# Starting ScalarE's decay factors one turn earlier in the expert loop of a perceiver block

## The chip, the cores and the metric

The kernel runs on one core of a Trainium2 chip (trn2). The time is the device time of one execution in microseconds (us). The engines are named as in the profile: PE (TensorE, matrix products; PEld its weight loads), ACT (ScalarE, activation functions and copies out of PSUM), DVE (VectorE, elementwise work and scans), POOL (GpSimd) and SP (SyncE, which issues most transfers). Each engine runs its own list of instructions in order; engines wait for each other at semaphores.

## The reference, cut to what matters

Sixteen sequences of 64 tokens with 512 features pass one block: cross attention to a context, a selective scan (a state-space layer), and a mixture of 16 experts of which each token takes 4.

```python
x = x + xattn(layernorm(x), ctx, ctx, Wq, bq, Wk, bk, Wv, bv)
x = x + ssm(layernorm(x), x_proj_w, dt_proj_w, dt_proj_b, A_log, D, B_proj_w, C_proj_w, conv_w, conv_b, out_proj_w)
x = x + moe(layernorm(x), gate_weight, e_bias, gate_proj, up_proj, down_proj)

def step(h, inp):                       # inside ssm, over 64 time steps, 1024 channels, 16 states
    x_t, dt, B_t, C_t = inp
    A_disc = jnp.exp(dt[:, :, None] * A[None])
    h = A_disc * h + dt[:, :, None] * B_t[:, None, :] * x_t[:, :, None]
    y_t = jnp.einsum('bds,bs->bd', h, C_t) + D[None, :] * x_t
    return (h, y_t)

act = jax.nn.silu(g) * u                # inside moe, g and u are the gate and up products of an expert
```

What matters here: for each of the 16 states there is a factor `A_disc` (the "decay"), and it is needed before that state's scan over time.

## The kernel before, in words

The 16 sequences go in 4 groups of 4 (256 tokens each). Groups 0 to 2 pass attention, scan and routing in an overlapped fashion; then the expert part follows in two waves. Wave 0 holds the tokens of groups 0 to 2 (39 blocks of 128 rows, each of one expert), wave 1 those of group 3 (23 blocks). While wave 0 is computed, the scan of group 3 runs beside it: this is the stage from about 955 to 1150 us of the trace.

The expert loop exists once on each engine, over the same turn number j, from -2 to 39 in wave 0. In turn j:

- PE does block_x_t(j+2) (L735, four transposes), gate_up(j+1) (L745, 8 matmuls), down(j-1) (L766, 4 matmuls) and hidden_t(j) (L754, two transposes).
- ACT does block_x_t(j+2) (L1048, a copy that gate_up(j+2) needs), gate_tanh(j+1) (L1052, needs gate_up(j+1), and DVE's hidden(j+1) needs it), keep_y(j-1) (L1058) and hidden_t(j) (L1062, a copy that down(j) needs). Last in the turn come the decays, if there are any.
- DVE does hidden(j+1) (L1388 and L1389), and behind it the scan parts that belong to turn j.
- SP issues the loads of the expert weights (three buffers), of the blocks of rows (three buffers) and of the scan's B and C rows (two buffers).

The scan of one state has four parts on DVE, each one instruction over 128x2048 elements: part 0 (L1241) input times B, part 1 (L1244) the scan itself, part 2 (L1247) times C, part 3 (L1251) adding to y_acc. Group 3 has states 0 and 1 done before the loop. The function `scan_parts(j)` gives the parts of turn j for states 2 to 15: two parts a turn from turn -1 to turn 28, one alone in turns 6, 13, 21 and 28. So part 1 is the last part of its turn for states 2 to 5 (turns -1, 1, 3, 5), 9 to 12 (turns 14, 16, 18, 20), 14 and 15 (turns 25 and 27), and the first of its turn for states 6 to 8 and 13 (turns 8, 10, 12, 23).

Each state's decay is eight ACT instructions (L998, 128x256 each) that write one of two buffers: state s+2 uses the buffer of state s. So `scan_decay` waits for `scan_rd`, which part 1 of state s raises, before it writes the decay of s+2. States 2 and 3 have theirs before the loop; states 4 to 15 get them inside it. For them ACT's loop looks into `scan_parts(j - 1)`, the parts of the turn before its own, and issues the decay of s+2 where it finds part 1 of s. SP's loop uses `scan_parts(j - 1)` in the same way for the loads of B and C.

When the last part is done (turn 28), PE computes the output projection of group 3 (L724) in turn 29, and normalisation, routing and dispatch of group 3 follow inside the loop's last turns.

Of the kernel before, what the change touches and what calls it, by code (L numbers as in the profile page):

```python
# [113 lines left out]
def scan_parts(q):  # L114

    n0 = 2 * SCAN_PARTS
    return [(n // SCAN_PARTS, n % SCAN_PARTS) for n in range(n0, NS * SCAN_PARTS)
            if (n - n0) * (BLOCKS[0] + 1 - REST) // (NS * SCAN_PARTS - n0) - 1 == q]
# [27 lines left out]
def perceiver_block(nc, x, ctx_t, ctx_n, wq_t, wk_w, wv_t, xp_t, dt_t, bc_t, ow_t, gate_t,  # L146
                    eg_t, eu_t, ed_t, params, bc_dram, out):
    with ExitStack() as es:
# [663 lines left out]
        def _(act):  # L812
# [13 lines left out]
            def norm_std(n, var=mv_, std=rstd, first=0):  # L826
                norms.n += 1
                act.wait_ge(var_rdy, norms.n)
                v = var[:, :].rearrange("p (n k) -> p n k", k=2)
                act.activation(std[:, first:first + n], v[:, first:first + n, 1], ACT.Sqrt, bias=epsc[:, 0:1])\  # L830
                   .then_inc(std_rdy, 1)
# [8 lines left out]
            def ffn_logits(c):  # L840

                n = NTS[c]
                norm_copy(ffn_xT(c), n)
                act.wait_ge(a_free, ja.n)
                act.nop().then_inc(fxt_rdy, 1)
                b = job_a()
                if c:
                    act.wait_ge(mask_rdy, c)
                act.activation(lgs[:, 0:n * E], b[:, 0:n * E], ACT.Exp, scale=-1.0).then_inc(a_free, 1)
                act.wait_ge(a_free, ja.n)  # L850
                act.nop().then_inc(lg_rdy, 1)

            def positions(c):

                n = NTS[c]
                b = job_a()
                if c:
                    act.wait_ge(slot_rdy, c)
                act.activation(pos[:, 0:n * E], b[:, 0:n * E], ACT.Copy).then_inc(a_free, 1)
                act.wait_ge(a_free, ja.n)  # L860
                act.nop().then_inc(pos_rdy, 1)
                if c == WAVES[WAVE_OF[c]][-1]:
                    b = job_a()
                    if WAVE_OF[c]:
                        act.wait_ge(tab_rdy, WAVE_OF[c])
                    act.activation(cnt[:, :], b[:, 0:E], ACT.Copy).then_inc(a_free, 1)
                    act.wait_ge(a_free, ja.n)
                    act.nop().then_inc(cnt_rdy, 1)
# [119 lines left out]
            def scan_decay(g, j, first=0, end=NBK):  # L988

                n = g * NS + j  # L990
                gt = GTS[g]
                if j == 0 and first == 0:
                    act.wait_ge(dl_rdy, g + 1)
                if n >= 2 and first == 0:
                    act.wait_ge(scan_rd, n - 1)
                for k in range(first, end):
                    c = C_A + k * NS + j
                    ins = act.activation(dA[n % 2][:, k * gt:(k + 1) * gt], dlt[g][:, k, :], ACT.Exp,  # L998
                                         scale=par[:, c:c + 1])
                if end == NBK:  # L1000
                    ins.then_inc(da_rdy, 1)
# [44 lines left out]
            def block_x_t(q):  # L1046
                act.wait_ge(xt_full, q + 1)
                act.activation(xbT[q % 2].rearrange("p c t -> p (c t)"), bank[q % 2][:, :], ACT.Copy).then_inc(xt_rdy, 1)  # L1048

            def gate_tanh(q):  # L1050
                act.wait_ge(gu_full, q + 1)
                act.activation(hid[q % 2], bank[2 + q % 2][:, 0:I], ACT.Tanh, scale=0.5).then_inc(th_rdy, 1)  # L1052

            def keep_y(q):
                act.wait_ge(y_full, q + 1)
                if q >= NX:
                    act.wait_ge(yb_out[q % NX], 16 * (q // NX))
                act.activation(yb[q % NX], bank[4 + q % 2][:, :], ACT.Copy).then_inc(y_rdy, 1)  # L1058

            def hidden_t(q):  # L1060
                b = job_a()
                act.activation(hidT[q % 2].rearrange("p c t -> p (c t)"), b[:, 0:I], ACT.Copy).then_inc(a_free, 1)  # L1062

            def experts(w):
                q0, n = BLOCK0[w], BLOCKS[w]
                for j in range(-2, n + 1):
                    if j + 2 < n:
                        block_x_t(q0 + j + 2)
                    if 0 <= j + 1 < n:
                        gate_tanh(q0 + j + 1)  # L1070
                    if 0 <= j - 1:
                        keep_y(q0 + j - 1)
                    if 0 <= j < n:
                        hidden_t(q0 + j)
                    if w == 0 and j == OUT_STEP:
                        norm_std(NTS[NGR - 1])
                    if w == 0 and j == OUT_STEP + 1:
                        ffn_logits(NGR - 1)
                    if w == 0 and j == OUT_STEP + 3:
                        positions(NGR - 1)  # L1080
                    if w == 0:
                        for state, part in scan_parts(j - 1):
                            if part == 1 and state + 2 < NS:
                                scan_decay(NGR - 1, state + 2)

# [26 lines left out]
            positions(NGR - 2)  # L1112
            scan_decay(NGR - 1, 3)
            experts(0)
            experts(1)


# [486 lines left out]
```

## Time and profile before

| | us |
|---|---|
| median of 3 runs (lowest to highest) | 1391.52 (1389.0 to 1396.4) |
| profiled execution, its own time | 1391.52 |
| span of that execution, first to last instruction | 1389.8 |

| engine | busy us | share of the span |
|---|---|---|
| PE | 1067.9 | 77% |
| DVE | 990.1 | 71% |
| ACT | 610.4 | 44% |
| POOL | 126.6 | 9% |

The busy shares are means over stages that differ. The chain that ended last is DVE for 43% of the span, PE for 37% and transfers for 9%. How to read the rows below: a row of the order in time gives start, length, engine, line, instruction, what it writes and reads, how many were merged (x8), and in brackets how long the engine was idle before it and whom it waited for. A row of groups gives count, busy us, mean ns of one, and the idle time in front of the group with its releaser.

### The profile page before, as it was taken

Reading aid. Unit: us, or ns where it says so; the run is one execution under the profiler, and the core shown is the slowest. Engines: PE = TensorE matmul, PEld = TensorE weight load, DVE = VectorE, ACT = ScalarE, POOL = GpSimd, SP = SyncE. Lnnn points to the kernel's source line nnn. Section 1 sums busy time; section 2 is a strip of 40 time slices with the busy share of each in tenths; the row PEclk is TensorE's granted clock in tenths of the full one; section 3 lists DMA queues with packets and bytes.
Section 4 is the critical chain, followed back from the end, with each engine's and each line's share of the span. In section 5 each row is a group of like instructions: output and inputs, shape, how many; then the busy total and the mean of one; then the engine's idle time right before and its main releaser. Section 6 shows DMA issues by size and latency. Waiting matters only on the chain.

```text
span 1389.8 us, 12665 instructions
## 1 busy us (share of the span) xinstructions
PE 1067.9 (77%) x3996; PEld 693.3 (50%) x3996; DVE 990.1 (71%) x934; ACT 610.4 (44%) x1350; POOL 126.6 (9%) x113
## 2 busy tenths in 40 slices
PE   6996754866597569769657776935999999989993
PEld 4774633645374346547435554632445454545451
DVE  1201399877989999997899998885999994313312
ACT  4442564434275545526645553632554532223221
POOL 0010002211000023000003300012000000223102
PEclk9998987777798788779978978956999999999997
DMA  7346005999310044330004414018899994999994
GB/s 269 106 147 262 17 16 195 403 396 346 136 36 8 17 128 146 97 139 14 15 18 128 151 38 145 8 40 291 317 355 366 356 363 144 367 342 406 409 402 122
DMA packets 114033, 266.15 MB, mean 192 GB/s; under 512 B 10160, under 2 KB 43056, under 8 KB 113968
## 3 DMA queue, kind: packets, MB, share of 16 engines
q1 hardware_dynamic: 98096, 207.16, 42.8%
q0 software_dynamic: 15872, 58.20, 10.8%
q8 instruction: 32, 0.52, 0.2%
q14 instruction: 33, 0.27, 0.1%
HBM read 197.03 MB, written 68.29 MB: 191 GB/s over the span
## 4 chain that ended last, share of the span: by engine, by line
DVE 43%; PE 37%; DMA 9%; ACT 6%; issue 3%; POOL 1%; SPq 0%; POOLq 0%; DVEq 0%; ACTq 0%
DVE state L1244 14%; PE bank L745 10%; DVE state L1241 7%; DVE y_acc L1251 7%; PE bank L713 7%; DVE state L1247 6%; PE bank L766 5%; PE bank L640 4%; DMA ctx<-in_ctx_t 4%; PE bank L663 3%; DMA queries_ctx<-in_dt_t 2%; ACT decay L998 2%; PE bank L735 1%; DMA bc_bcast<-bc_scratch 1%; PE bank L641 1%
## 5 line engine op out<-in xcount | busy, mean ns | idle before, releaser
L1244 DVE TENSOR_TENSOR_SCAN state<-decay,state 128x2048 f32<-128x2048 f32 x64 | 282.9, 4420 | 13.2 <-ACT decay L998 12.2
L745 PE MATMUL bank<-expert_w,block_x_t 128*128 128x512 f32 x496 | 228.6, 604 | 10.0 <-ACT block_x_t L1048 10.0
L640 PE MATMUL bank<-ctx,queries_ctx 128*128 128x256 f32 x512 | 153.9, 453 | 43.2 <-ACT queries_ctx L887 22.8
L640 PEld LDWEIGHTS bank<-ctx,queries_ctx 128*128 128x128 f32 x512 | 110.3, 227 | 76.7 <-ACT queries_ctx L887 25.0
L1251 DVE TENSOR_TENSOR y_acc<-y_acc,state 128x2048 f32<-128x2048 f32 x64 | 146.6, 2291 | 1.9
L663 PE MATMUL bank<-probs,ctx 128*128 128x256 f32 x512 | 133.5, 419 | 18.2 <-ACT probs L922 13.8
L1247 DVE TENSOR_TENSOR state<-state,bc_bcast 128x2048 f32<-128x2048 f32 x64 | 146.1, 2283 | 1.1
L745 PEld LDWEIGHTS bank<-expert_w,block_x_t 128*128 128x128 f32 x496 | 91.8, 195 | 103.9 <-issue 91.8
L998 ACT ACTIVATE decay<-delta_odd,params 128x256 f32<-128x256 f32 x256 | 106.3, 497 | 80.9 <-DVE state L1244 71.3
L1534 POOL DMA_INDIRECT dispatched<-ffn_x,slot x32 | 65.6, 2050 | 814.7 <-DVE slot L1333 806.2
L998 ACT ACTIVATE decay<-delta_even,params 128x256 f32<-128x256 f32 x256 | 107.0, 499 | 71.6 <-DVE state L1244 63.0
L1388 DVE SCALAR_TENSOR_TENSOR hidden<-hidden,bank 128x256 f32<-128x256 f32 x62 | 26.1, 421 | 147.4 <-ACT hidden L1052 135.7
L663 PEld LDWEIGHTS bank<-probs,ctx 128*128 128x128 f32 x512 | 104.8, 210 | 44.4 <-ACT probs L922 15.9
L766 PE MATMUL bank<-expert_w,hidden_t 128*128 128x512 f32 x248 | 117.0, 594 | 2.9 <-ACT hidden_t L1062 2.9
L713 PE MATMUL bank<-normed_t,queries_ctx 128*128 128x256 f32 x512 | 114.8, 387 | 4.8 <-DMA queries_ctx<-in_dt_t 3.6
L713 PEld LDWEIGHTS bank<-normed_t,queries_ctx 128*128 128x128 f32 x512 | 98.5, 194 | 22.8 <-DMA queries_ctx<-in_dt_t 6.3
L1241 DVE TENSOR_TENSOR state<-u_even,bc_bcast 128x2048 f32<-128x2048 f32 x32 | 73.3, 2292 | 20.6 <-DMA bc_bcast<-bc_scratch 19.5
L1052 ACT ACTIVATE hidden<-bank 128x256 f32<-128x256 f32 x62 | 23.6, 380 | 139.3 <-PE bank L745 134.5
L766 PEld LDWEIGHTS bank<-expert_w,hidden_t 128*128 128x128 f32 x248 | 46.8, 190 | 61.1 <-issue 57.4
L915 ACT ACTIVATE queries_ctx<-bank 128x512 f32<-128x512 f32 x64 | 36.2, 587 | 87.9 <-PE bank L663 87.9
L1241 DVE TENSOR_TENSOR state<-u_odd,bc_bcast 128x2048 f32<-128x2048 f32 x32 | 73.3, 2290 | 1.2 <-DMA bc_bcast<-bc_scratch 0.2
L1058 ACT ACTIVATE block_y<-bank 128x512 f32<-128x512 f32 x62 | 36.9, 595 | 72.1 <-PE bank L766 69.5
(184 smaller groups left out, 1284.9 us busy)
## 6 DMA issues: line engine op xcount, KB each, us to landing
dispatched<-ffn_x POOLq DMA_DIRECT2D x38, 1024.0 KB, 16.7
expert_w<-in_eg_t SPq DMA_DIRECT2D x62, 512.0 KB
expert_w<-in_eu_t SPq DMA_DIRECT2D x62, 512.0 KB
expert_w<-in_ed_t SPq DMA_DIRECT2D x62, 512.0 KB
ctx<-in_ctx_t SPq DMA_DIRECT2D x32, 512.0 KB, 7.1
ctx<-in_ctx_n SPq DMA_DIRECT2D x32, 512.0 KB, 4.1
bc_bcast<-bc_scratch SPq DMA_DIRECT2D x64, 256.0 KB, 5.3
block_x<-dispatched SPq DMA_DIRECT2D x62, 256.0 KB
```

The lines of the kernel that those rows point to most:

```text
L640: pe.matmul(o, QT[g][:, k, c, qb * P:(qb + 1) * P], ctxT[n % 2][:, c, :], start=(c == 0), stop=False)
L663: mm = pe.matmul(b[:, cc * Q:(cc + 1) * Q], ctxN[n % 2][:, j, c * P:(c + 1) * P], probT[n % 2][:, j, :], start=(j == 0), stop=(j == KC - 1))
L713: mm = pe.matmul(b[:, kk * gt:(kk + 1) * gt], w[:, c, (k + kk) * P:(k + kk + 1) * P], xT[g][:, c, :], start=(c == 0), stop=(c == DC - 1))
L745: mm = pe.matmul(o, xbT[q % 2][:, c, :], w_gu[q % NW][:, :, c, :], start=(c == 0), stop=(c == DC - 1))
L766: mm = pe.matmul(bank[4 + q % 2][:, :], hidT[q % 2][:, c, :], w_dn[q % NW][:, c, :], start=(c == 0), stop=(c == IC - 1))
L998: ins = act.activation(dA[n % 2][:, k * gt:(k + 1) * gt], dlt[g][:, k, :], ACT.Exp, scale=par[:, c:c + 1])
L1058: act.activation(yb[q % NX], bank[4 + q % 2][:, :], ACT.Copy).then_inc(y_rdy, 1)
L1241: step(dve.tensor_tensor(h3, u[g], bs, ALU.mult))
L1244: dve.tensor_tensor_scan(h, dA[n % 2][:, 0:sw], h, 0.0, ALU.mult, ALU.add).then_inc(scan_rd, 1)
L1247: step(dve.tensor_tensor(h3, h3, cs, ALU.mult))
L1251: dve.tensor_tensor(acc_[:, 0:sw], acc_[:, 0:sw], h, ALU.add).then_inc(step_done, 1)
L1534: pool.indirect_dma_start(xd[WAVE_OF[c]], bass.IndirectOffsetOnAxis(slot[:, i:i + 1].bitcast(U32), 0), fx[:, t, :], None).then_inc(dispatc ...
```

## The change

One argument in ACT's loop: the decays are looked up in the parts of the loop's own turn, no longer in those of the turn before.

```diff
@@ -1079,7 +1079,7 @@
                     if w == 0 and j == OUT_STEP + 3:
                         positions(NGR - 1)
                     if w == 0:
-                        for state, part in scan_parts(j - 1):
+                        for state, part in scan_parts(j):
                             if part == 1 and state + 2 < NS:
                                 scan_decay(NGR - 1, state + 2)
```

The instructions of PE, DVE, SP and POOL stay in their order. On ACT the twelve decays move ahead by one turn, that is past block_x_t, gate_tanh, keep_y and hidden_t of one turn. First ACT's queue of before in turns 3 and 4, around the decay of state 6. The numbers behind the names are those of the buffers; hidden_0 is gate_tanh of an even block.

```order
L1048 ACTIVATE block_x_t_1<-bank1 128x512
L1052 ACTIVATE hidden_0<-bank2 128x256
L1058 ACTIVATE block_y_2<-bank4 128x512
L1062 ACTIVATE hidden_t_1<-bank6 128x256
L1048 ACTIVATE block_x_t_0<-bank0 128x512
L1052 ACTIVATE hidden_1<-bank3 128x256
L1058 ACTIVATE block_y_0<-bank5 128x512
L1062 ACTIVATE hidden_t_0<-bank7 128x256
L998 ACTIVATE decay<-delta_odd,params 128x256 x8
L1048 ACTIVATE block_x_t_1<-bank1 128x512
```

Turn 3 is the first four rows, turn 4 the next four, and the decay (8 instructions) closes turn 4, while the scan of state 4 that it needs is a part of turn 3. The last row belongs to turn 5. Now the same stretch of the changed program:

```order
L1048 ACTIVATE block_x_t_1<-bank1 128x512
L1052 ACTIVATE hidden_0<-bank2 128x256
L1058 ACTIVATE block_y_2<-bank4 128x512
L1062 ACTIVATE hidden_t_1<-bank6 128x256
L998 ACTIVATE decay<-delta_odd,params 128x256 x8
L1048 ACTIVATE block_x_t_0<-bank0 128x512
L1052 ACTIVATE hidden_1<-bank3 128x256
L1058 ACTIVATE block_y_0<-bank5 128x512
L1062 ACTIVATE hidden_t_0<-bank7 128x256
L1048 ACTIVATE block_x_t_1<-bank1 128x512
```

The decay closes turn 3, the turn whose parts hold the scan of state 4. Block_x_t of block 6, gate_tanh of block 5, the block_y copy and the hidden_t copy of turn 4 now stand behind it.

## Rows read from the trace of the kernel before

**Rows 1.** Stages: us, then busy (x) of PE, PEld, DVE, ACT, POOL; clock, DMA share, GB/s.

```profile
963.10:1150.00 186.90, 176.82 (x534) 89.52 (x533) 181.58 (x118) 89.84 (x216) 0.00 (x0) 1.00 0.95 349
...
1200.00:1370.00 170.00, 160.42 (x479) 81.06 (x477) 40.24 (x78) 48.04 (x109) 23.36 (x25) 0.99 0.94 367
```

**Rows 2.** Groups by line, 963 to 1150 us: count, busy, mean ns, idle before, releaser.

```profile
L745 PE MATMUL bank<-expert_w,block_x_t 128*128 128x512 f32 x240 | 108.8, 596 | 8.3 <-ACT block_x_t L1048 8.3
L1244 DVE TENSOR_TENSOR_SCAN state<-decay,state 128x2048 f32<-128x2048 f32 x14 | 61.9, 4421 | 0.3
...
L998 ACT ACTIVATE decay<-delta_odd,params 128x256 f32<-128x256 f32 x96 | 39.6, 496 | 24.7 <-DVE state L1244 24.6
...
L1388 DVE SCALAR_TENSOR_TENSOR hidden<-hidden,bank 128x256 f32<-128x256 f32 x31 | 13.0, 421 | 19.3 <-ACT hidden L1052 18.3
```

**Rows 3.** The page's costliest groups, whole span: the scan line.

```profile
L1244 DVE TENSOR_TENSOR_SCAN state<-decay,state 128x2048 f32<-128x2048 f32 x64 | 282.9, 4420 | 13.2 <-ACT decay L998 12.2
```

**Rows 4.** DVE in order of time: start, length, instruction, idle before.

```profile
976.12 0.42 DVE L1388 SCALAR_TENSOR_TENSOR hidden<-hidden,bank 128x256 f32<-128x256 f32 x1
...
983.68 0.42 DVE L1388 SCALAR_TENSOR_TENSOR hidden<-hidden,bank 128x256 f32<-128x256 f32 x1
...
989.12 0.42 DVE L1388 SCALAR_TENSOR_TENSOR hidden<-hidden,bank 128x256 f32<-128x256 f32 x1
...
1013.85 0.42 DVE L1388 SCALAR_TENSOR_TENSOR hidden<-hidden,bank 128x256 f32<-128x256 f32 x1 [1.07 <-ACT hidden L1052]
...
1024.53 2.29 DVE L1247 TENSOR_TENSOR state<-state,bc_bcast 128x2048 f32<-128x2048 f32 x1
1026.85 0.42 DVE L1388 SCALAR_TENSOR_TENSOR hidden<-hidden,bank 128x256 f32<-128x256 f32 x1
```

**Rows 5.** ACT in order of time.

```profile
970.68 3.30 ACT L998 ACTIVATE decay<-delta_odd,params 128x256 f32<-128x256 f32 x8 [3.49 <-DVE state L1244]
973.89 0.57 ACT L1048 ACTIVATE block_x_t<-bank 128x512 f32<-128x512 f32 x1
974.36 0.36 ACT L1052 ACTIVATE hidden<-bank 128x256 f32<-128x256 f32 x1
...
978.25 0.38 ACT L1052 ACTIVATE hidden<-bank 128x256 f32<-128x256 f32 x1 [2.29 <-PE bank L745]
...
1013.38 0.37 ACT L1052 ACTIVATE hidden<-bank 128x256 f32<-128x256 f32 x1
...
1025.61 3.29 ACT L998 ACTIVATE decay<-delta_odd,params 128x256 f32<-128x256 f32 x8
```

**Rows 6.** PE in order of time.

```profile
494.90 1.11 PE L651 MATMUL bank<-params,probs 128*128 128x128 f32 x4 [6.38 <-ACT probs L908]
...
974.51 3.70 PE L745 MATMUL bank<-expert_w,block_x_t 128*128 128x512 f32 x8 [1.45 <-ACT block_x_t L1048]
...
1019.50 3.60 PE L745 MATMUL bank<-expert_w,block_x_t 128*128 128x512 f32 x8
...
1025.36 3.60 PE L745 MATMUL bank<-expert_w,block_x_t 128*128 128x512 f32 x8
...
1149.17 1.10 PE L724 MATMUL bank<-out_w,y_acc 128*128 128x512 f32 x2 [1.74 <-issue]
...
1227.22 1.95 PE L735 MATMUL bank<-params,block_x 128*128 128x128 f32 x8 [3.09 <-issue]
```

**Rows 7.** Stretches in and after PE pauses, columns as in rows 1.

```profile
453.80:456.70 2.90, 0.00 (x0) 0.00 (x0) 2.72 (x9) 2.90 (x8) 0.00 (x0) 1.00 0.18 40
...
494.90:499.70 4.80, 4.80 (x13) 3.61 (x14) 4.73 (x3) 2.02 (x5) 0.00 (x0) 0.50 0.12 25
499.80:503.00 3.20, 3.20 (x13) 2.05 (x13) 3.20 (x2) 1.02 (x4) 0.00 (x0) 1.00 0.64 199
...
1227.30:1230.20 2.90, 2.90 (x10) 2.15 (x11) 0.00 (x0) 1.19 (x2) 0.00 (x0) 0.50 1.01 398
1230.40:1233.00 2.60, 2.60 (x7) 1.15 (x6) 0.00 (x0) 0.00 (x0) 0.00 (x0) 1.00 0.73 256
```

## The prediction

> **What bounds the kernel now.** The views were read in this order: busy time by stage, groups by line in the stage that the change touches, then the three engines in order of time, last the granted clock around pauses of PE. The edited loop runs while wave 0 of the experts is computed, 963 to 1150 us. There the reader is to see DVE busy 181.6 of 186.9 us and PE 176.8 of 186.9, at clock 1.00 [rows 1]: two engines close to full, DVE the fuller. After it, 1200 to 1370 us, DVE is busy a quarter of the time and PE 160 of 170 us [rows 1], so PE carries the end and nothing there can win back a delay handed to it.
>
> In order of time DVE's pattern repeats every two turns of the loop. Turn A is hidden, part 0, scan (part 1); turn B is hidden, part 2, part 3. From hidden to hidden A takes 983.68 - 976.12 = 7.56 us, B takes 989.12 - 983.68 = 5.44 us, 13.00 in all, without a pause [rows 4]. PE needs 1025.36 - 1019.50 = 5.86 us for a block, 11.72 for two [rows 6]. It has 1.28 us to spare per pair, which it shows as a wait for ACT's block_x_t (8.3 us in all) [rows 2]. So DVE sets the pace, by 1.3 us.
>
> DVE never waits for a decay here: 0.3 us idle before 14 scans [rows 2]. The 12.2 us before the scan line that the page shows [rows 3] belong to earlier stages, which the change leaves alone. ACT does wait for DVE, 24.6 us before the decays [rows 2], and in the trace a decay starts exactly where the scan ends, 970.68 [rows 5]. This wait costs nothing now: in the old order ACT has already served the next turn's tanh when it comes to it.
>
> **What moves.** Twelve decays (states 4 to 15, 8 instructions each: the 96 of [rows 2]). No instruction, transfer or wait is added; PE, DVE, SP and POOL keep their order. A decay for state s+2 needs the scan of s finished, since both use one of two buffers. The old place is a turn behind that scan, the new one in the same turn, ahead of block_x_t(j+3) and tanh(j+2). DVE's hidden(j+2), which comes right behind turn j's parts, waits for that tanh. The wait was there before; what is new is who stands in the queue behind it.
>
> **The price of one decay.** Let T be the end of the scan. ACT has finished the rest of turn j well before T, because DVE spends up to 7.56 us in the turn after its tanh. From a decay's start ACT needs 973.89 - 970.68 = 3.21 us to block_x_t and 974.36 - 970.68 = 3.68 to tanh [rows 5]; DVE's hidden starts 1013.85 - 1013.38 = 0.47 behind tanh's start [rows 4, 5]. So hidden(j+2) can start at T + 4.15. Before, it started at T.
> Where the scan closes its turn (turns -1, 1, 3, 5, 14, 16, 18, 20: eight) nothing covers this: 8 x 4.15 = 33.2 us.
> Where the scan opens its turn (turns 8, 10, 12, 23: four), part 2 stands behind it and covers 1026.85 - 1024.53 = 2.32 us [rows 4]: 4 x (4.15 - 2.32) = 7.3 us.
> Sum 40.5 us. What else could be late: tanh(j+3) needs gate_up(j+3), which needs block_x_t(j+3). PE starts it at T + 974.51 - 970.68 = T + 3.83, tanh follows 978.25 - 974.51 = 3.74 later, hidden 0.47 after that: T + 8.04 [rows 4 to 6]. DVE is free for it at T + 4.15 + 5.44 = T + 9.59. That is 1.55 us of slack, so at full clock PE stays hidden in the pairs. In the turns with one part alone (6 and 21, in each of which DVE waits 1.07 us for tanh today [rows 4]) DVE is free at T + 4.15 + (5.44 - 2.32) = T + 7.27 and waits 0.8, then about 0.4 once more because PE follows at 5.86: 0.1 each over today; the light turn 13 gets about 0.6 that it does not have now. Add 1: 41.5 us.
>
> **The clock.** The pair now takes 13.00 + 4.15 = 17.15 us and PE works 11.72 of it. As gate_up(j+3) waits for one copy, the missing 5.43 us come in one piece. What such a pause does to the clock is bounded from three places. One of 6.38 us [rows 6] leaves 0.50 over the next 4.8 us and 1.00 after it; one of 3.09 us [rows 6] leaves 0.50 over the next 3.0 and then 1.00; yet one of at least 2.9 us passed at 1.00 [rows 7]. 0.50 is the lower of the two levels, 1.2 against 2.4 GHz. 5.43 lies between the two pauses that were followed by it, so I take 3.9 us at half rate, the middle. PE loses half of that, 1.95 us. Six closing scans have 1.55 us of slack against it: 6 x 0.4 = 2.4. The two followed by a light turn have none: 2 x 1.95 = 3.9. The pauses at opening scans are shorter (13.00 + 1.83 - 11.72 = 3.1 us) and I charge nothing. Clock term 6.3 us; it is 0 if the clock holds and 6 x 0.85 + 2 x 2.4 = 10 at 4.8 us. PE is not overrun: 11.72 + 1.95 is far under 17.15.
> The Trainium skill, "TensorE: Matmul & The Clock Gate", section "What's actually happening", says that "the default state is throttled, and activity releases the throttle". By that rule every one of the long pauses is charged, as in my sum; by the stretch that passed at 1.00 alone the sum would stop at 41.5. No trace before shows PE pausing 5.4 us in this loop, so which holds is open until the run.
>
> **The end.** After the last part DVE hands y_acc to the out projection, for which PE waits 1.74 us today (to 1149.17) [rows 6]. Three turns before it nothing of the new order is left (the last moved decay is state 15's, in turn 23), but PE has fallen back with DVE, and the order from there on is unchanged. The delay passes to the end in full. Transfers: the DMA share is 0.95 in this stage [rows 1] and the same bytes get more time; fuller weight buffers hold three blocks at most and PE does not wait for weights now. I take 0, with 3 us as the most it could return.
>
> Total 41.5 + 6.3 = 47.8 us on an execution of 1391.52 us (span 1389.8 plus 1.7 around it), which is also the median of the runs: 1391.5 + 47.8 = 1439.3, forecast 1439.
>
> **Rivals.**
> 1. The clock holds (or PE catches up): 1391.5 + 41.5 = 1433. For: one pause passed at full clock, and the pauses here are surrounded by dense work. Against: both longer pauses in [rows 7]. Chance 0.15.
> 2. PE becomes the bound: at the low clock throughout, two blocks cost twice 11.72 = 23.4 us instead of 13.0, over the eight closing pairs 8 x 10.4 = 83, with 7.3 for the others about 1482. For: the chain gate_up, tanh, hidden has only 1.55 us of slack. Against: the clock came back within 4.8 us in both places, and 12 us of dense work lie between pauses. Chance 0.03; a part of it, 1450 to 1460, 0.05.
> 3. Not slower: early decays remove what delays block_x_t. PE waits 8.3 us for that copy now [rows 2], and it does so because a decay stands ahead of it. If ACT reached the decay only after the scan's end, the queue would never be blocked and PE would gain some of it; DVE, the fuller engine, has only 2 x 1.07 us of such idle time to give back, so the best is 1389 to 1391. It decides from the point at which ACT's rest of the turn ends later than T; ACT is through 3.49 us ahead of T at 970.68 even in the old order, a turn later [rows 5]. Only at 1025.61, with an opening scan, did ACT come after the scan (1024.53) [rows 4, 5]. Chance 0.03.
> 4. Half of it is hidden: DVE or PE run ahead somewhere and the delays overlap, or the later stages give some back: 1408 to 1425. For: PE had slack at opening scans. Against: DVE has none. Chance 0.06.
>
> **How the numbers follow.** Forecast 0.68. The range reaches from the clock holding, less the 3 us that buffers might return and 2 for unseen waits, to the 10 us bound of the clock and a little more for ACT's start-up: 1428 to 1452. That leaves out rivals 3, 4 and most of 2. A difference under 0.5% (7 us) could not be told from none here. Faster 0.01, same 0.03, slower 0.96.
>
> **What would show it.** Between 963 and about 1197 us: DVE's hidden idle for ACT's hidden 4.1 to 4.2 us before eight turns and 1.8 before four; the scan line still without a wait; ACT's decays each at the end of a scan, with ACT's wait for it at closing scans longer than the 3.5 us of today, by about 2; PE's gate_up waiting about 5.4 us for block_x_t, about once in 17.2 us; the granted clock of the stage under 1.00, near 0.9. Stages before 960 us are unchanged, and those from the out projection on are the same length. Wrong would be: decays that start after a scan's end with ACT idle for nothing, a stage grown by less than 30 us, or PE busy without pause in it.

## The result and the profile after

| | before | after |
|---|---|---|
| median of the runs (lowest to highest), us | 1390.26 (1388.53 to 1396.4) | 1435.61 (1433.49 to 1438.27) |
| profiled execution, its own time, us | 1391.52 | 1434.95 |
| span of that execution, us | 1389.8 | 1432.4 |

The ratio of the changed kernel to the one before is 1.0325, with a 95% interval of 1.0289 to 1.0362: 45 us slower. The same kernel, measured a second time (below), gave 1.035, 1.0316 to 1.0384.

The stage that the change touches is bounded here by the first hidden on DVE and the first matmul of group 3's output projection. First it in the trace of the kernel before (columns as in rows 1: length; busy time of PE, PEld, DVE, ACT, POOL; granted clock; DMA share; GB/s):

```profile
963.10:1149.17 186.07, 176.00 (x532) 89.06 (x531) 180.80 (x117) 89.77 (x216) 0.00 (x0) 1.00 0.95 349
```

And the same two events in the trace after:

```profile
959.60:1194.47 234.87, 193.36 (x532) 95.15 (x531) 180.87 (x117) 88.15 (x215) 0.00 (x0) 0.92 0.82 275
```

DVE's busy time is the same to 0.1 us, the stage is 234.9 - 186.1 = 48.8 us longer, and the mean clock fell from 1.00 to 0.92. Who waits now is in the groups by line over this stage of the kernel after; they answer to [rows 2]:

```profile
L745 PE MATMUL bank<-expert_w,block_x_t 128*128 128x512 f32 x240 | 125.7, 673 | 41.1 <-ACT block_x_t L1048 41.1
L1244 DVE TENSOR_TENSOR_SCAN state<-decay,state 128x2048 f32<-128x2048 f32 x14 | 61.9, 4422 | 0.3
...
L998 ACT ACTIVATE decay<-delta_odd,params 128x256 f32<-128x256 f32 x96 | 39.6, 495 | 61.6 <-DVE state L1244 61.6
...
L1388 DVE SCALAR_TENSOR_TENSOR hidden<-hidden,bank 128x256 f32<-128x256 f32 x31 | 13.0, 421 | 67.9 <-ACT hidden L1052 67.6
```

PE waits 41.1 us for block_x_t, where it waited 8.3, and each record of gate_up has grown from 596 to 673 ns. ACT waits 61.6 us for scans, before 24.6. DVE's hidden waits 67.6 us for ACT's tanh; 15.9 of it stand before the first block, 51.8 in the stage, where there were 2.1. The scan itself still waits for nothing (0.3): no decay came too late or was needed earlier. The page's row of the scan over the whole span, which answers to [rows 3], says the same of the other stages:

```profile
L1244 DVE TENSOR_TENSOR_SCAN state<-decay,state 128x2048 f32<-128x2048 f32 x64 | 282.9, 4420 | 13.0 <-ACT decay L998 12.0
```

The new pattern is best seen in order of time. DVE of the kernel after, rows in which something is waited for and one scan; the seven hidden rows open turns 0, 1, 4, 5, 6, 7 and 8:

```profile
971.36 0.42 DVE L1388 SCALAR_TENSOR_TENSOR hidden<-hidden,bank 128x256 f32<-128x256 f32 x1 [4.18 <-ACT hidden L1052]
...
978.19 0.42 DVE L1388 SCALAR_TENSOR_TENSOR hidden<-hidden,bank 128x256 f32<-128x256 f32 x1 [1.42 <-ACT hidden L1052]
...
998.62 4.42 DVE L1244 TENSOR_TENSOR_SCAN state<-decay,state 128x2048 f32<-128x2048 f32 x1
1007.22 0.42 DVE L1388 SCALAR_TENSOR_TENSOR hidden<-hidden,bank 128x256 f32<-128x256 f32 x1 [4.18 <-ACT hidden L1052]
...
1012.83 0.42 DVE L1388 SCALAR_TENSOR_TENSOR hidden<-hidden,bank 128x256 f32<-128x256 f32 x1 [0.20 <-ACT hidden L1052]
...
1024.55 0.42 DVE L1388 SCALAR_TENSOR_TENSOR hidden<-hidden,bank 128x256 f32<-128x256 f32 x1 [4.18 <-ACT hidden L1052]
...
1030.15 0.42 DVE L1388 SCALAR_TENSOR_TENSOR hidden<-hidden,bank 128x256 f32<-128x256 f32 x1 [2.53 <-ACT hidden L1052]
...
1036.01 0.42 DVE L1388 SCALAR_TENSOR_TENSOR hidden<-hidden,bank 128x256 f32<-128x256 f32 x1 [0.46 <-ACT hidden L1052]
```

The scan of state 4 ends at 998.62 + 4.42 = 1003.04, and hidden starts at 1007.22: 4.18 us. In [rows 4] a hidden behind such a closing scan starts without a gap (983.68). The turn after it opens with 0.20, the first such one with 1.42 (behind the longer pause at the start), and those behind light turn 6 with 2.53 and 0.46. Then two of the waits where the scan opens its turn, and the one behind light turn 13:

```profile
1060.24 0.42 DVE L1388 SCALAR_TENSOR_TENSOR hidden<-hidden,bank 128x256 f32<-128x256 f32 x1 [1.86 <-ACT hidden L1052]
...
1075.08 0.42 DVE L1388 SCALAR_TENSOR_TENSOR hidden<-hidden,bank 128x256 f32<-128x256 f32 x1 [1.86 <-ACT hidden L1052]
...
1080.68 0.42 DVE L1388 SCALAR_TENSOR_TENSOR hidden<-hidden,bank 128x256 f32<-128x256 f32 x1 [2.53 <-ACT hidden L1052]
```

ACT of the kernel after, between those rows, answers to [rows 5]:

```profile
1003.08 3.30 ACT L998 ACTIVATE decay<-delta_odd,params 128x256 f32<-128x256 f32 x8 [5.47 <-DVE state L1244]
1006.28 0.57 ACT L1048 ACTIVATE block_x_t<-bank 128x512 f32<-128x512 f32 x1
1006.76 0.36 ACT L1052 ACTIVATE hidden<-bank 128x256 f32<-128x256 f32 x1
...
1012.34 0.38 ACT L1052 ACTIVATE hidden<-bank 128x256 f32<-128x256 f32 x1 [3.99 <-PE bank L745]
```

ACT stands idle for 5.47 us with the decay at the head of its queue, starts it 0.04 us after the scan's end, and block_x_t and tanh follow 3.20 and 3.68 us later, just as they followed a decay before. What PE makes of it answers to [rows 6]:

```profile
1006.91 5.40 PE L745 MATMUL bank<-expert_w,block_x_t 128*128 128x512 f32 x8 [3.63 <-ACT block_x_t L1048]
1012.14 1.88 PE L766 MATMUL bank<-expert_w,hidden_t 128*128 128x512 f32 x4
```

gate_up waits 3.63 us for the copy, and then takes 1012.14 - 1006.91 = 5.23 us. With the clock held (an experiment below) it takes 3.54. The granted clock shows why. It is 0.98 over the first 0.8 us of gate_up; the two stretches behind that answer to [rows 7]:

```profile
1007.70:1011.00 3.30, 3.30 (x5) 1.35 (x4) 3.27 (x3) 0.66 (x2) 0.00 (x0) 0.50 0.76 274
1011.20:1024.60 13.40, 9.76 (x32) 5.12 (x31) 8.95 (x6) 5.45 (x14) 0.00 (x0) 1.00 0.82 237
```

For 3.3 us PE runs at the lower level, 1.2 GHz, then at 2.4 GHz until after the next pause.

### The profile page after: what moved, and what is told of

The parts are those of the page before. It is cut to its first block, busy times and chain, and to the rows that moved or that the text cites. A ratio compares the mean times of both kernels' runs of the same rounds, so it can differ in the third digit from the quotient of the medians.

```text
span 1432.4 us, 12665 instructions
## 1 busy us (share of the span) xinstructions
PE 1084.5 (76%) x3996; PEld 698.7 (49%) x3996; DVE 990.2 (69%) x934; ACT 610.1 (43%) x1350; POOL 127.2 (9%) x113
## 3 DMA queue, kind: packets, MB, share of 16 engines
q1 hardware_dynamic: 98096, 207.16, 42.6%
## 4 chain that ended last, share of the span: by engine, by line
DVE 41%; PE 38%; ACT 8%; DMA 8%; issue 3%; POOL 1%; SPq 0%; POOLq 0%; DVEq 0%; ACTq 0%
DVE state L1244 14%; PE bank L745 13%; DVE state L1241 7%; PE bank L713 6%; DVE y_acc L1251 6%; DVE state L1247 5%; PE bank L766 5%; ACT decay L998 4%; PE bank L640 3%; PE bank L663 3%; DMA queries_ctx<-in_dt_t 2%; DMA ctx<-in_ctx_t 2%; DMA bc_bcast<-bc_scratch 2%; PE bank L735 1%; PE bank L641 1%
## 5 line engine op out<-in xcount | busy, mean ns | idle before, releaser
L745 PE MATMUL bank<-expert_w,block_x_t 128*128 128x512 f32 x496 | 243.7, 638 | 43.5 <-ACT block_x_t L1048 43.5
L745 PEld LDWEIGHTS bank<-expert_w,block_x_t 128*128 128x128 f32 x496 | 96.7, 205 | 147.4 <-issue 101.1
L663 PE MATMUL bank<-probs,ctx 128*128 128x256 f32 x512 | 135.4, 424 | 18.8 <-ACT probs L922 14.4
```

Of the source, the lines that this page charges most:

```text
L663: mm = pe.matmul(b[:, cc * Q:(cc + 1) * Q], ctxN[n % 2][:, j, c * P:(c + 1) * P], probT[n % 2][:, j, :], start=(j == 0), stop=(j == KC - 1))
L745: mm = pe.matmul(o, xbT[q % 2][:, c, :], w_gu[q % NW][:, :, c, :], start=(c == 0), stop=(c == DC - 1))
```

## Experiments

Medians taken on different chips scatter by some us (those of the kernel before lie between 1386 and 1390), and so do the parts of an execution that no kernel here changes: over these profiles the first hidden falls between 959 and 967 us. So each experiment is given with its ratio to the kernel before on the same chip, and with the length of the stage in its profile, which repeats far better.

| kernel | median us | ratio to before (95% interval) | stage us | stage against before | DVE's hidden waits, us |
|---|---|---|---|---|---|
| before | 1390.26 | 1 | 186.1 | 0 | 2.1 |
| after | 1435.61 | 1.0325 (1.0289 to 1.0362) | 234.9 | +48.8 | 51.8 |
| closing scans only | 1431.62 | 1.0323 (1.0275 to 1.037) | 226.5 | +40.4 | 43.0 |
| opening scans only | 1402.21 | 1.0111 (1.0065 to 1.0157) | 197.4 | +11.3 | 12.3 |
| wait alone | 1403.57 | 1.0113 (1.0055 to 1.017) | 198.0 | +11.9 | 14.4 |
| half of each decay | 1417.41 | 1.0204 (1.0168 to 1.024) | 212.7 | +26.6 | 29.3 |
| clock held | 1431.22 | 1.0304 (1.0259 to 1.035) | 229.3 | +43.2 | 46.0 |
| a turn later | 1389.4 | 1.0009 (0.9982 to 1.0036) | 184.2 | -1.9 | 0 |
| third buffer | 1387.8 | 0.9984 (0.9955 to 1.0014) | 184.0 | -2.1 | 0 |

Theory: ACT's queue is blocked by a decay that waits for a scan of the same turn, and DVE then waits for the tanh behind it. Rivals: a price of the work itself wherever it stands, a fixed price per move, or the clock as the main cause. Of the run times alone, the ratios say enough for closing scans (at least 38 us over before, so not 30), the wait alone (at least 7.6, so not 2) and half of each decay (at most 33, so not 45). With opening scans alone the interval is 9 to 22 us and holds both expectations; there the stage decides.

**Which decays cost.** First the eight behind closing scans alone:

```diff
@@ -1081,5 +1081,8 @@
                     if w == 0:
-                        for state, part in scan_parts(j - 1):
-                            if part == 1 and state + 2 < NS:
-                                scan_decay(NGR - 1, state + 2)
+                        for q in (j - 1, j):
+                            parts = scan_parts(q)
+                            for i, (state, part) in enumerate(parts):
+                                closing = i == len(parts) - 1
+                                if part == 1 and state + 2 < NS and closing == (q == j):
+                                    scan_decay(NGR - 1, state + 2)
 
```

> Only the eight decays whose scan closes its turn move (states 4 to 7 and 11 to 14 of group 3); the four behind opening scans stay a turn behind. Theory (the queue of ACT is blocked: hidden can start only behind decay, block_x_t and tanh): eight waits of 4.18 us = 33.4, 2.4 more behind them and about 3.8 in light turns 6 and 21 where PE at the low clock is late, so 38 us over before (35 to 42), about 1428. Rival (every moved decay costs the same, 45/12 = 3.8 us): 30 us over before, 1420.

Then the four behind opening scans alone; the edit is the same but for the last comparison:

```diff
-                                if part == 1 and state + 2 < NS and closing == (q == j):
+                                if part == 1 and state + 2 < NS and closing == (q == j - 1):
```

> Only the four decays behind opening scans move (states 8, 9, 10 and 15). Theory: four waits of 1.86 us = 7.4 us, up to 2.5 more in light turn 13, so 7 to 10 us over before, 1398 to 1400; DVE's part 2 hides 2.3 us of each. Rival (every moved decay costs the same): 15 us, 1405.

Measured in the stage: +40.4 us for eight and +11.3 for four. The equal price (30 and 15) is out; its 3.8 us per decay lies under what a closing one costs (5.0) and over an opening one (2.8). The first is in its range of 35 to 42, the second is 1.3 over its range. Behind the closing scans of the first kernel DVE waits 4.18 us eight times, as in the changed one. In order of time on DVE of this second kernel:

```profile
1029.53 0.42 DVE L1391 SCALAR_TENSOR_TENSOR hidden<-hidden,bank 128x256 f32<-128x256 f32 x1 [1.86 <-ACT hidden L1052]
...
1064.82 0.42 DVE L1391 SCALAR_TENSOR_TENSOR hidden<-hidden,bank 128x256 f32<-128x256 f32 x1 [2.52 <-ACT hidden L1052]
```

The wait of 1.86 is the expected one. The 2.52 stands behind light turn 13, and 0.20 behind the last one; both are PE running late at the low clock. Three of the four pauses of PE in front of these gate_up are 2.85 us long in this kernel (the fourth is 1.3), and behind each of the three the clock was at its lower level.

**The wait without the work.**

```diff
@@ -1084,2 +1084,5 @@
                                 scan_decay(NGR - 1, state + 2)
+                        for state, part in scan_parts(j):
+                            if part == 1 and state + 2 < NS:
+                                act.wait_ge(scan_rd, (NGR - 1) * NS + state + 1)
 
```

> Decays stand where they stood before; ACT only waits for the same scan a turn earlier, with no work behind the wait. Theory: tanh still comes behind the wait and block_x_t, 0.48 us, and hidden 0.47 behind it, so 8 x 0.95 = 7.6 us over before, none at opening scans: 1398, DVE's eight waits at 0.95 us, clock 1.00. Rival (the decay's work beside DVE and PE costs, or the clock does, not the wait): 0 to 2 us, 1390 to 1392.

DVE and then ACT around a closing scan of this kernel:

```profile
994.60 4.42 DVE L1247 TENSOR_TENSOR_SCAN state<-decay,state 128x2048 f32<-128x2048 f32 x1
1000.03 0.42 DVE L1391 SCALAR_TENSOR_TENSOR hidden<-hidden,bank 128x256 f32<-128x256 f32 x1 [1.01 <-ACT hidden L1052]
```

```profile
999.06 0.60 ACT L1048 ACTIVATE block_x_t<-bank 128x512 f32<-128x512 f32 x1 [7.01 <-DVE state L1247]
999.55 0.38 ACT L1052 ACTIVATE hidden<-bank 128x256 f32<-128x256 f32 x1
```

The scan ends at 999.02, ACT's copy starts 0.04 behind it, tanh 0.49 later, hidden 1.01 us behind the scan (0.95 expected), eight times: 8.1 us. So ACT's early wait alone costs DVE time, although every decay stands where it stood. The rival's 0 to 2 us is out. The total was 11.9 and not 7.6, and the expected clock of 1.00 did not hold either (0.97). PE's pause in this kernel, and what came after it at 1112 us:

```profile
1109.40:1111.30 1.90, 0.00 (x1) 0.00 (x0) 1.31 (x1) 0.56 (x2) 0.00 (x0) 1.00 0.92 176
1112.70:1116.00 3.30, 3.30 (x5) 1.33 (x4) 2.10 (x1) 3.30 (x9) 0.00 (x0) 0.50 1.01 408
```

Of four pauses of about 2.0 us, this one and one at 998 us were followed by the lower level, the two between were not. This one comes before light turn 21 and leaves 2.52 us of waiting behind it, and 0.46 in the next turn. DVE's 14.4 us are 8.1 at closing scans, 4.5 of PE running late after a fall of the clock (1.31 + 0.19 + 2.52 + 0.46), and 1.60 + 0.25 in light turns 6 and 13, where the clock was at 1.00. In turn 6 gate_up is done at about 1017.6, but ACT starts tanh only at 1018.37, since the decay in its old place stands ahead of it (from 1014.70 on). The 1.07 us that the kernel before has in that turn come from a decay ahead of tanh too: it starts at 1009.70, and tanh 3.68 us later, at 1013.38 [rows 5].

**Half of the work.**

```diff
@@ -1083,3 +1083,6 @@
                             if part == 1 and state + 2 < NS:
-                                scan_decay(NGR - 1, state + 2)
+                                scan_decay(NGR - 1, state + 2, NBK // 2)
+                        for state, part in scan_parts(j):
+                            if part == 1 and state + 2 < NS:
+                                scan_decay(NGR - 1, state + 2, 0, NBK // 2)
 
```

> Four of each decay's eight instructions move, the other four stay a turn behind. Theory: the wait is 0.95 us plus the length of what stands behind the scan, 1.6 us: 8 x 2.55 = 20.4, 4 x 0.23 = 0.9, and 0 to 5 from the clock (PE pauses 3.8 us per pair): 21 to 26 us over before, 1411 to 1416. Rival (the price is a fixed one for any early wait): the full 45 us, 1435.

```profile
1004.74 0.42 DVE L1391 SCALAR_TENSOR_TENSOR hidden<-hidden,bank 128x256 f32<-128x256 f32 x1 [2.59 <-ACT hidden L1052]
...
1020.38 0.42 DVE L1391 SCALAR_TENSOR_TENSOR hidden<-hidden,bank 128x256 f32<-128x256 f32 x1 [2.59 <-ACT hidden L1052]
```

DVE waits 2.59 us at closing scans: 0.95 expected for what stands behind, 1.6 for four decay instructions. With 1.01, 2.59 and 4.18 us for none, four and eight instructions, the wait grows by 0.40 us for each. A fixed price is out. The stage grew by 26.6 us, 0.6 more than the upper end of the expectation.

**The clock by itself.** The order of the changed kernel, with extra matmuls on PE ahead of the waiting gate_up; this kernel does more on PE than is needed. The wait for the bank (`h_rdy`) had to come ahead of them. Four matmuls of the program show as eight in the profile (x8), for the extra ones as for gate_up.

```diff
@@ -120,2 +120,5 @@
 
+HOLD = {q: 6 if q == 2 else 4 for q in (2, 4, 6, 8, 17, 19, 21, 23)}
+
+
 def a_jobs():
@@ -738,6 +741,8 @@
             def gate_up(q):
-                pe.wait_ge(xt_rdy, q + 1)
-                pe.wait_ge(gu_in[q % NW], 32 * (q // NW + 1))
                 if q >= 2:
                     pe.wait_ge(h_rdy, q - 1)
+                for _ in range(HOLD.get(q, 0)):
+                    pe.matmul(bank[2 + q % 2][:, :], ident, ow[:, 0, :], start=True, stop=True)
+                pe.wait_ge(xt_rdy, q + 1)
+                pe.wait_ge(gu_in[q % NW], 32 * (q // NW + 1))
                 o = bank[2 + q % 2][:, :].rearrange("p (g i) -> p g i", g=2)
```

> The changed kernel, with four extra matmuls of 128x512 on PE (six at the first) ahead of the gate_up that waits, in the eight turns behind closing scans; their result is overwritten. Theory: they fill some 3.4 us of the pause, the clock stays at 1.00, DVE's waits of 4.18 us stay, but the 0.20 behind them goes, and light turns 6 and 21 wait 0.8 us, not 2.5: 5 to 7 us less than the changed kernel, 1428 to 1431. Rival (the clock falls anyway, or the gate_up chain is late for another reason): 1435 or more. Rival 2 (most of the 45 us is the clock): near 1400.

PE of this kernel: extra matmuls, the rest of the pause, gate_up at its full pitch:

```profile
1022.41 3.60 PE L745 MATMUL bank<-out_w,params 128*128 128x512 f32 x8
1027.75 3.70 PE L750 MATMUL bank<-expert_w,block_x_t 128*128 128x512 f32 x8 [1.74 <-ACT block_x_t L1053]
1031.29 1.02 PE L771 MATMUL bank<-expert_w,hidden_t 128*128 128x512 f32 x2
```

DVE of this kernel, at turn 5's closing scan and the light turn behind it:

```profile
1028.07 0.42 DVE L1393 SCALAR_TENSOR_TENSOR hidden<-hidden,bank 128x256 f32<-128x256 f32 x1 [4.18 <-ACT hidden L1057]
...
1031.97 0.42 DVE L1393 SCALAR_TENSOR_TENSOR hidden<-hidden,bank 128x256 f32<-128x256 f32 x1 [0.83 <-ACT hidden L1057]
...
1037.84 0.42 DVE L1393 SCALAR_TENSOR_TENSOR hidden<-hidden,bank 128x256 f32<-128x256 f32 x1 [0.46 <-ACT hidden L1057]
```

The 4.18 us stay, the light turn waits 0.83 and 0.46 us, as the prediction had it for a clock that holds (0.8 and 0.4), and the 0.20 of the other turns are gone. The stage is 229.3 us, 5.6 less than the changed kernel's, and its mean clock 0.99. So the falls behind closing scans cost 5.6 us of the 48.8, and 43.2 are there without them. One fall is left in this kernel, behind an opening scan: DVE waits 2.54 us behind light turn 13, where it waits 0.83 in the kernel with half of each decay, whose clock stays at 1.00 there. By estimate that is 1.7 us more, so the clock's share is 7.3 us and the rest 41.5. The medians, 1431.22 against 1435.61, are 4.4 us apart, and their intervals overlap (1.0259 to 1.035 and 1.0289 to 1.0362), so that the first rival (1435 or more) is out by the trace and not by the run times. The second (near 1400) is out by both.

**The place without the wait.** Two ways to have it. A turn later:

```diff
@@ -1081,3 +1081,3 @@
                     if w == 0:
-                        for state, part in scan_parts(j - 1):
+                        for state, part in scan_parts(j - 2):
                             if part == 1 and state + 2 < NS:
```

> The decays move the other way, to two turns behind their scan (a turn later than before). Theory: ACT never waits for a scan, no copy stands behind a waiting decay, PE's 8.3 us of waiting for block_x_t go, but DVE sets the pace and gives back only its 2 x 1.07 us in light turns: 0 to 2 us less than before, 1388 to 1390. Rival (PE's waits cost time): 5 to 8 us less. Rival 2 (decays come too late for the scan): slower, and DVE's scan waits for ACT.

And the changed order with a third decay buffer, so that the buffer is free a state earlier:

```diff
@@ -248,2 +248,9 @@
         pick_ = sb("route_pick", TOPK * 6 * E)
+        dA3 = sb("decay_3", SW)
+
+        def decay_of(n):
+
+            s = n - (NGR - 1) * NS
+            k = n % 2 if s < 4 else (s - 2) % 3
+            return dA3[:, :] if k == 2 else dA[k]
 
@@ -994,6 +1001,6 @@
                 if n >= 2 and first == 0:
-                    act.wait_ge(scan_rd, n - 1)
+                    act.wait_ge(scan_rd, n - 2 if n >= (NGR - 1) * NS + 4 else n - 1)
                 for k in range(first, end):
                     c = C_A + k * NS + j
-                    ins = act.activation(dA[n % 2][:, k * gt:(k + 1) * gt], dlt[g][:, k, :], ACT.Exp,
+                    ins = act.activation(decay_of(n)[:, k * gt:(k + 1) * gt], dlt[g][:, k, :], ACT.Exp,
                                          scale=par[:, c:c + 1])
@@ -1243,3 +1250,3 @@
                     dve.wait_ge(da_rdy, n + 1)
-                    dve.tensor_tensor_scan(h, dA[n % 2][:, 0:sw], h, 0.0, ALU.mult, ALU.add).then_inc(scan_rd, 1)
+                    dve.tensor_tensor_scan(h, decay_of(n)[:, 0:sw], h, 0.0, ALU.mult, ALU.add).then_inc(scan_rd, 1)
                     dve.wait_ge(scan_rd, n + 1)
```

> The changed kernel with a third decay buffer, so that a decay in the new place needs the scan of the state before, which is long done: same order, no wait. Theory (the wait is all): the 45 us go, and it ends where e6 does, 1388 to 1391, with ACT not idle before decays. Rival (the place of the work in ACT's queue costs by itself, as 3.2 us ahead of block_x_t): 3.2 us less whatever hides, 8 x 3.2 = 26 us at most, 1400 to 1416.

Groups by line in the stage, of the kernel with decays a turn later, then of the one with a third buffer:

```profile
L745 PE MATMUL bank<-expert_w,block_x_t 128*128 128x512 f32 x240 | 108.0, 593 | 0.0
...
L998 ACT ACTIVATE decay<-delta_odd,params 128x256 f32<-128x256 f32 x96 | 39.5, 499 | 0.0
```

```profile
L752 PE MATMUL bank<-expert_w,block_x_t 128*128 128x512 f32 x240 | 108.0, 592 | 0.0
...
L1005 ACT ACTIVATE decay<-delta_odd,params 128x256 f32<-128x256 f32 x96 | 39.5, 499 | 0.0
```

Neither ACT nor PE waits at these lines at all. With the same order on ACT as the changed kernel, the third buffer takes the whole 48.8 us away. So the work in that place costs nothing, and the wait in front of it is the cause. Both stages are 2 us shorter than before (1.07 us of waiting in each of two light turns), which is less than the medians can show, and the 8.3 us that PE waited for block_x_t before [rows 2] were worth no more than that.

**A version that beats both.** With those waits gone DVE still sets the pace in the stage and PE has 1.3 us to spare per pair, so the scan parts were spread over more turns. `REST` is the number of wave 0's turns left for the projection and what follows; the decays stand a turn later as above.

```diff
@@ -80,3 +80,3 @@
 NX = 3
-REST = 10
+REST = 9
 OUT_STEP = BLOCKS[0] - REST
@@ -1081,3 +1081,3 @@
                     if w == 0:
-                        for state, part in scan_parts(j - 1):
+                        for state, part in scan_parts(j - 2):
                             if part == 1 and state + 2 < NS:
```

> As e6 (decays two turns behind their scan), and the 56 scan parts spread over 30 turns in place of 29 (REST 9), output projection in turn 30. Theory (in the stage DVE sets the pace at 13.0 us per two turns and PE needs 11.7): per turn DVE has less, the 30 turns up to the projection's take about 185 us against 184.2 for 29 in e6, and one turn of 5.9 us falls away behind it: 4 to 5 us less than e6, 1384. Rival (PE or the transfers, at a share of 0.96 already, are the bound): no gain, 1389.

> As e6, with the parts spread over two turns more (REST 8). Theory: PE bound in the stage, 5.87 us a turn, 7 us less than e6, 1382, if group 3's dispatch still lands before wave 1's first blocks are loaded (it has some 14 us today, the later projection costs it less than that). Rival: dispatch comes late and PE waits at the start of wave 1: 1389 or more.

> As e6, with the parts spread over three turns more (REST 7). Theory: nothing more to win in the stage, PE is the bound, and the dispatch of group 3 has 2 turns less before wave 1: equal to e8 or up to 8 us more, 1382 to 1390. Rival (DVE would still be the bound at e8): 2 us less than e8.

The last two have 8 and 7 in the place of 9. And 8 with the constant as the only edit, with the decays where they were before:

> The kernel before with REST 8 alone, decays one turn behind their scan as before. It tells whether e8's gain is the spreading or the decays' place. Theory (spreading; the place is free as long as DVE sets the pace, and PE's waits for block_x_t begin to count where PE does): between before and e8, 1380 to 1386, with PE waiting some us for block_x_t in the stage. Rival (the place plays no part): equal to e8.

| kernel | median us | ratio to before (95% interval) | stage, us | rest of the span behind it, us |
|---|---|---|---|---|
| decays later, REST 10 | 1389.4 | 1.0009 (0.9982 to 1.0036) | 184.2 | 238.1 |
| decays later, REST 9 | 1383.19 | 0.9965 (0.9944 to 0.9987) | 184.6 | 234.2 |
| decays later, REST 8 | 1379.23 | 0.9952 (0.993 to 0.9975) | 187.4 | 228.8 |
| decays later, REST 7 | 1383.33 | 0.998 (0.9951 to 1.001) | 192.6 | 226.1 |
| old place, REST 8 | 1383.93 | 0.9966 (0.9941 to 0.999) | 190.1 | 229.4 |

REST 8 has the lowest median and ratio, 0.48% under the kernel before, with an interval clear of 1 (that of REST 9 overlaps it). Against REST 10 it gains 10 us by the medians and 6.1 us by the stage and the rest of the span, where 7 were expected; REST 9 gains 6 and 3.5, where 4 to 5 were expected. Its stage has two turns more and lasts 3.2 us longer than with REST 10, and what follows has two turns less and is 9.3 us shorter. In it PE is the bound:

```profile
958.90:1146.30 187.40, 185.77 (x569) 94.55 (x567) 182.45 (x121) 92.62 (x224) 0.00 (x0) 1.00 1.00 366
```

PE is busy 185.8 of 187.4 us. With REST 7 the stage grows by another 5.2 us for its further turn, nearly PE's full 5.9, and behind it PE pauses at the start of wave 1 (2.7, 3.6 and 2.2 us in its trace) where REST 8 has one pause of 3.7; what these wait for is not shown. In the old place with REST 8, PE's waits for the copy behind a decay appear again, and now they lengthen the stage (190.1 against 187.4):

```profile
L745 PE MATMUL bank<-expert_w,block_x_t 128*128 128x512 f32 x256 | 115.6, 594 | 3.3 <-ACT block_x_t L1048 3.3
```

The medians of these two kernels (1383.93 and 1379.23) differ the same way, but their intervals overlap, so that this last step rests on the stage of one profile each.

**Once more the changed kernel.** No edit.

> The changed kernel once more, unedited. In its first profile the stage between the first expert block and the output projection grew by 48.8 us, the span by 42.6, since what lies ahead was 3.5 us and what follows 2.7 us shorter than in the profile before. Theory (these two are scatter of executions): the stage is again 234 to 236 us, ahead and behind fall anywhere in the 959 to 967 and 238 to 246 us that the other kernels showed, and the median stands 45 to 50 us over before. Rival (the later stages give some back): the part behind is near 238 again, and the median near 45.

```profile
960.40:1195.35 234.95, 193.43 (x533) 95.14 (x531) 180.91 (x117) 88.23 (x215) 0.00 (x0) 0.92 0.81 276
```

The stage is 234.95 us, to 0.1 us the one of the first profile; ahead of it stood 960.4 us and behind it 238.1. The part behind came out as the rival had it, near 238 again. But it was 238.1 in the kernel with decays a turn later as well, where nothing had been lost, and 245.7 with the third buffer, so that the difference to before (240.6) can't be put down to the change. The ratio of 1.035 is 48.5 us on 1386.18, where the rival had 45. No part of the loss is shown to be given back later.

## Why the prediction was right, and where it was off

**Which engine sets the pace: held.** DVE's order and busy time are the same; it waits 49.7 us more in the stage, and the stage is 48.8 us longer.

**The price of a closing decay: held.** 4.15 us forecast, 4.18 measured, eight times (33.4). The 0.03 between is the gap that DVE has between its large instructions and hidden anyway ([rows 4]: 1024.53 + 2.29 = 1026.82, next start 1026.85), counted into the wait. An opening one was forecast at 4.15 - 2.32 = 1.83 and measured 1.86, four times (7.4). The experiments with no, half and all of the work behind the wait show that it is made of what stands between the scan's end and tanh. The scans of states 14 and 15 (turns 25 and 27) open their turns too and don't close them, but no decay hangs on them, so the count of eight and four holds.

**What is late next: held, one size a little off.** With the clock held there is no wait in the turn behind a closing one, which the slack of 1.55 us asks for, and a light turn has 0.83 and 0.46 us (0.8 and 0.4 forecast). When gate_up lost 1.7 us, 0.20 came through. Light turn 13 was put at 0.6; it is 0.83 without a fall.

**The clock term: right in kind, one step wrong in its working, one left out.** The forecast took a pause of 5.43 us in one piece. It is 3.63. The 5.43 was worked out at the full clock, but PE itself spends 1.7 us more on gate_up at the low clock, and these come out of the pause; and a pause shows some 0.26 us shorter in the trace than such a sum has it (1.28 against 1.02 in the kernel before). So the figure to look up in [rows 7] was nearer to the pause of 3.09 than to that of 6.38, and the time at the low level 3.4 us rather than 3.9: gate_up lost 1.7 us, not 1.95. In the sum: 1.42 + 5 x 0.20 = 2.4 us behind six of the closing scans, forecast 6 x 0.4 = 2.4. That these agree is luck: five of the waits are half of the forecast, and the first is longer because PE had paused 7.31 us before it; 2 x 2.53 behind turns 6 and 21 against 2 x 0.83 without the fall, 3.4, forecast 3.9. The stretch of 2.9 us that "passed at 1.00" says little against this: it lies inside a pause, while the other two figures are from behind one. Inside the changed kernel's pauses of 3.63 us the clock reads 1.00 too (1003.3 to 1006.8 us), and it falls 0.8 us after PE has started again.
The Trainium skill ("TensorE: Matmul & The Clock Gate", section "What's actually happening") says that the throttled state is the default and that activity releases it. The trace agrees in direction: the clock fell in or behind each of the eight pauses at closing scans.
The step that missed is that pauses at opening scans cost nothing. Two of the four are 2.85 us long (3.1 forecast); one of these was followed by the low level in the changed kernel (1075 us), and behind light turn 13 DVE waited 2.53 us where 0.6 was forecast. With opening scans alone it was three of three. And behind that turn even the kernel with the clock held at closing scans waits 2.54. So the clock term, forecast at 6.3 us, is 5.6 at closing scans and by estimate 1.7 at an opening one, 7.3 in all; the rest, forecast at 41.5, comes out at 41.5.

**The sum.** Waits of DVE in the stage: 33.4 + 7.4 + 2.4, and in light turns 6 and 21 2 x (2.53 + 0.46) less the 2.1 of before, 3.9, and 2.5 behind turn 13: 49.6 us. The trace has 51.8 - 2.1 = 49.7. The stage grew by 48.8. Of the 0.9 between, some 0.6 are the 0.03 us gaps counted into 21 more waits, and 0.2 a wait for a load of B and C rows that only the kernel before has (an estimate). Forecast were 47.8. The medians grew by 45.4 us in the first measurement and 49.4 in the second; the span of the first profiled execution grew by 42.6, since what lies ahead of the stage was 3.5 us shorter than in the profile before and what lies behind it 2.7.

**The rivals.** The clock holding would have given a stage some 41.5 us longer, worked out above from the kernel that holds it at closing scans, and it did not hold. PE was not overrun (193 of 235 us busy). The case "not slower" needed ACT to come late to the decay; it came 5.47 us early. That half would be hidden did not occur. With the clock holding (1433) the time would have lain in the range as well; that it fell is told by the traces and not by the total.

## What to carry to other kernels

An instruction issued earlier in an in-order queue is only early if what it waits for is already done; otherwise everything behind it is late, and the price is the length of the work between the wait's end and the first instruction that the pacing engine needs. Read it off the trace as the distance from the releaser's end to that instruction, take off what the pacing engine still has to do meanwhile, and count the places. To issue work earlier, first take away its wait (another buffer did it here, at no cost in time), and if an engine is paced by another one, spread the pacing engine's work before polishing the other's waits.

## What was not expected of the hardware

Pauses of PE shorter than the ones weighed in the prediction were followed by the lower clock level: some 2.0 us in two of four cases (wait alone) and one of four (half of each decay), and 2.85 us in one of two (changed kernel, both times it was measured) and three of three (opening scans only). Those of 3.63 us were in all seven cases (changed kernel). Those of 1.73 us (six, with the clock held) and of 1.0 us (before) were not. A low stretch of some 3.3 us behind these pauses cost a gate_up 1.5 to 1.7 us (behind the first pause of the stage, 7.31 us long, it was 2.9: 6.62 against 3.70 us), and whether that reached the end was decided by the 1.55 us of slack in the chain.
